# Linear attention: order of the mask and the maximum on VectorE, of the attention product and the query projections on TensorE

## The diff under test

On VectorE, the mask of tile n-4 moves from the head of the step to behind the statistics of n and n-2, and the maximum over the queries of n-2 moves ahead of the key and value statistics. On TensorE, the attention product of tile n-4 moves from ahead of the query projections of n-1 to behind them. No operation is added or taken away.

```diff
@@ VectorE, the work of one step
-                if st.has(4):
-                    n = st.n(4)
-                    dve.wait_ge(gram_ready, n + 1)
-                    after(dve, att_ready, n)
-                    nc.vector.tensor_tensor(gram[:], p_out[:, D:D + P], k.const("gram"), ALU.mult).then_inc(
-                        gram_masked, 1)
                 if st.has(0):
                     n, s = st.n(0), st.slot(0)
                     if st.starts(4):
...
                     nc.vector.bn_stats(stats[:], row(k.x, n)).then_inc(ln, 1)
                 if st.has(2):
                     n, s = st.n(2), st.slot(2)
+                    q3 = p_q[s][:].rearrange("p (h k) -> p h k", k=QK)
+                    dve.wait_ge(q_ready, n + 1)
+                    nc.vector.tensor_reduce(qmax[:], q3, AX.X, ALU.max).then_inc(max_ready, 1)
                     dve.wait_ge(kv_ready, n + 1)
 
                     nc.vector.bn_stats(kvstats[:, 0:6], p_kv[:, 0:QK])
...
                     nc.vector.bn_aggr(mv[:], stats[:]).then_inc(mv_ready, 1)
+                if st.has(4):
+                    n = st.n(4)
+                    dve.wait_ge(gram_ready, n + 1)
+                    after(dve, att_ready, n)
+                    nc.vector.tensor_tensor(gram[:], p_out[:, D:D + P], k.const("gram"), ALU.mult).then_inc(
+                        gram_masked, 1)
                 if st.has(2):
                     n, s = st.n(2), st.slot(2)
                     q3 = p_q[s][:].rearrange("p (h k) -> p h k", k=QK)
                     e3 = qexp[:].rearrange("p (h k) -> p h k", k=QK)
-                    nc.vector.tensor_reduce(qmax[:], q3, AX.X, ALU.max).then_inc(max_ready, 1)
                     hold(dve, kv_ln, n + 1)
@@ TensorE, the work of one step
                     t.then_inc(xt_ready, 1)
-                if st.has(4):
-                    n, s = st.n(4), st.slot(4)
-                    pe.wait_ge(gram_masked, n + 1)
-                    pe.wait_ge(v_ready, n + 1)
-                    nc.tensor.matmul(p_out[:, 0:D], gram[:], v[:, s, :], start=True, stop=True).then_inc(att_ready, 1)
                 if st.has(1):
                     n = st.n(1)
...
                     project_q(0)
                     project_q(1).then_inc(q_ready, 1)
+                if st.has(4):
+                    n, s = st.n(4), st.slot(4)
+                    pe.wait_ge(gram_masked, n + 1)
+                    pe.wait_ge(v_ready, n + 1)
+                    nc.tensor.matmul(p_out[:, 0:D], gram[:], v[:, s, :], start=True, stop=True).then_inc(att_ready, 1)
                 if st.has(3):
```

## What the kernel has to compute

```python
# x: (T=16, B=128, E=256) as this block reads it; 16 query heads of width K=64
q = (x @ Wq.T + bq).reshape(T, B, H, K)
k = layer_norm(x @ Wk.T + bk, k_gamma, k_beta)
v = layer_norm(x @ Wv.T + bv, v_gamma, v_beta)
s = jnp.cumsum(jnp.einsum('tbk,tbd->tbkd', k, v), axis=0)
s = s * jax.lax.rsqrt(jnp.arange(1, T + 1))[:, None, None, None]
qn = jnp.mean(jax.nn.softmax(q, axis=-1), axis=2)
attn = jnp.einsum('tbk,tbkd->tbd', qn, s)
# x = x + attn(layernorm(x))
```

## Baseline

| what | us |
|---|---|
| median of 3 runs (lowest, highest) | 1031.56 (1030.9, 1035.53) |
| profiled execution: its own time | 1027.1 |
| profiled execution: span | 1025.4 |
| mean granted TensorE clock, share of full speed | 0.925 |
| busy TensorE / VectorE / ScalarE / GpSimd | 871.5 / 556.6 / 393.2 / 287.2 |

### One profiled run, no edit

One profiled execution on the slowest core, in us unless ns is written; L12 is line 12 of the kernel. 1 busy time (PEld: TensorE's weight loads), 2 busy tenths in 40 slices (PEclk: granted clock), 3 DMA queues, 4 the chain that ended last, 5 costly groups with the idle time before them and its releaser, 6 DMA issues. The chain is left out here.

```text
span 1025.4 us, 22889 instructions
## 1 busy us (share of the span) xinstructions
PE 871.5 (85%) x7649; PEld 649.9 (63%) x7650; DVE 556.6 (54%) x1409; ACT 393.2 (38%) x1108; POOL 287.2 (28%) x454
## 2 busy tenths in 40 slices
PE   4888856999999734999999499999995599999985
PEld 2444424777777633999999367777773366666663
DVE  3999973555555532343433255545541467777753
ACT  1444431445444410212121033434332367776752
POOL 1666641111110342000000222111202454444321
PEclk9999975999999756999999799999998899999986
DMA  5796003000000011111112400000000000000000
GB/s 173 269 377 206 15 21 103 10 14 8 12 8 2 1 42 62 37 36 36 36 36 67 144 17 12 17 10 10 5 1 16 5 13 9 19 20 18 14 12 31
DMA packets 37873, 49.78 MB, mean 49 GB/s; under 512 B 4852, under 2 KB 32404, under 8 KB 37688
## 3 DMA queue, kind: packets, MB, share of 16 engines
q1 hardware_dynamic: 34312, 40.07, 11.8%
q0 software_dynamic: 2640, 7.21, 2.1%
q10 hardware_dynamic: 864, 1.76, 0.5%
HBM read 36.68 MB, written 12.33 MB: 48 GB/s over the span
## 5 line engine op out<-in xcount | busy, mean ns | idle before, releaser
L782 DVE TENSOR_REDUCE a_smax<-a_p_s 128x4 f32<-128x512 f32 x128 | 82.0, 683 | 53.5 <-PE a_p_s L900 53.5
L790 DVE TENSOR_SCALAR a_q_t<-a_p_q,constants,a_q_bias 128x128 f32<-128x128 f32 x128 | 43.8, 405 | 99.8 <-PE a_p_q L854 99.8
L715 ACT ACTIVATE a_prob<-a_p_s 128x512 f32<-128x512 f32 x128 | 66.1, 602 | 68.6 <-PE a_p_s L961 68.6
L1290 PEld LDWEIGHTS e_p_h<-e_xs_t,e_w_now 128*128 128x128 f32 x736 | 87.3, 195 | 2.0 <-issue 0.9
L1290 PE MATMUL e_p_h<-e_xs_t,e_w_now 128*128 128x128 f32 x736 | 87.5, 278 | 0.5 <-issue 0.5
L1276 PE MATMUL e_p_y<-w,e_hidden_t 128*128 x368 | 83.2, 379 | 0.0
L170 POOL TENSOR_SCALAR a_rstd<-a_mv 128x1 f32<-128x1 f32 x32 | 6.1, 189 | 250.9 <-DVE a_mv L805 250.9
L1276 PEld LDWEIGHTS e_p_y<-w,e_hidden_t 128*128 128x128 f32 x368 | 68.1, 190 | 8.6
L1212 ACT ACTIVATE e_hidden_t<-e_p_h,e_b_now 128x128 f32<-128x128 f32 x92 | 26.3, 369 | 112.1 <-PE e_p_h L1290 112.1
L1228 DVE TENSOR_SCALAR e_hidden_t<-e_p_h,e_b_now 128x128 f32<-128x128 f32 x92 | 25.9, 344 | 73.7 <-PE e_p_h L1290 73.7
L525 PE MATMUL l_p_q<-l_wq,l_xn_t 128*128 128x512 f32 x128 | 61.4, 603 | 0.0
(11 more groups left out here) (263 smaller groups left out, 2010.3 us busy)
## 6 DMA issues: line engine op xcount, KB each, us to landing
w<-in_w_w SPq DMA_DIRECT2D x16, 1024.0 KB, 13.0
tokens_by_expert<-l_zero SPq DMA_DIRECT2D x23, 128.0 KB, 3.3
e_xs<-tokens_by_expert SPq DMA_DIRECT2D x23, 128.0 KB, 2.0
experts_output<-e_y POOLq DMA_DIRECT2D x23, 128.0 KB, 2.0
x<-in_x_seq SPq DMA_DIRECT2D x4, 512.0 KB, 5.2
x_by_sequence<-x SPq DMA_DIRECT2D x16, 128.0 KB, 1.7
x<-x_by_sequence SPq DMA_DIRECT2D x4, 512.0 KB, 6.3
out<-p_result SPq DMA_DIRECT2D x16, 128.0 KB, 1.7
```

What stands on the lines that cost most here:

```text
L715: nc.scalar.activation(prob[:, i, :], p_s[i][:], ACT.Exp).then_inc(exp_ready, 1)
L782: nc.vector.tensor_reduce(smax[:, i, 0:4], halves(p_s[i][:]), AX.X, ALU.max).then_inc(max_ready, 1)
L790: t = nc.vector.tensor_scalar(q_t[:, half, parity], p_q[:, half * P:(half + 1) * P], k.const("parity")[:, parity:parity + 1], q_bias[:, ha ...
L1290: t = nc.tensor.matmul(o, w1_now[:, s, i, j * P:(j + 1) * P], xs_t[:, i, :], start=i == 0, stop=i == KD - 1)
```

## Timing with the edit

The edit cost 1.0% of the run time.

The changed kernel takes 1041.87 us (median, 1037.31 to 1047.53) against 1031.51 for the kernel before (1028.16 to 1035.53): a ratio of 1.010, 95% interval 1.0074 to 1.0125. It is slower, by about 10 us.

The account below looks back on a forecast made before the run. VectorE was taken to set the pace; 4.0 us from slow steps plus 0.25 for the mask's wait, less 0.4 for the delayed L504, left 3.9: 1031.56 - 3.9 = 1027.7 us, range 1024.5 to 1031.0.

Parts of the forecast that it names:

- VectorE sets the pace: Between 100 and 120 us VectorE is busy 19.38 us of 20, TensorE 17.21; time saved per tile on VectorE should reach the end.
- The failed step: On TensorE, the attention product (0.70 us) moves into 0.93 us idle before L557, ending near 112.3, before L504 at 112.87.
- The strongest way to a slower time: Attention product too late, L504 waits 0.5 us in each of 13 steps: 1036 us; slower by over 0.5% given chance 0.07.
- VectorE's reordering gains: On VectorE, every step was to take 7.6 us, saving 0.61 us in about 6.5 steps, 4.0 us in all.
- two losses: In VectorE's 8.23 us step: 0.23 us idle before the mask, and L499 taking 0.63 us instead of 0.41.
- 6.5 slow steps: Steps from reciprocal to reciprocal of 8.23 us, alternating with 7.62; about 6.5 of the 13 from 35.2 to 137.4 us.
- The collision with GpSimd: VectorE's L499 starts inside GpSimd's L367 and takes 0.63 us; ahead of it, as expected after the change, 0.41.
- The 0.23 us ahead of the mask: VectorE idle before L455, laid to L575's product ending at 98.75; ready work put ahead was to remove it.
- The two small terms at the stage's end: 0.25 us won from the mask's wait at 137.88; 0.4 us lost where the last query projection delays L504.
- The delayed statistics of the rows cost nothing: Later row statistics from VectorE hurt nothing, since GpSimd is in L371 until about 100.84 anyway.

## Afterwards

### Why the prediction was wrong

Forecast was 1027.7 us, a small gain; measured were 1041.87, a loss of 10.

**Main cause.** The change puts the attention product of tile n-4 behind the query projections on TensorE, so it ends 4.46 us after these start (99.16 to 103.62) instead of 0.17 us after (107.83 to 108.00). ScalarE may write the values of tile n-2 only once that product has read the slot they share (two slots, four tiles in flight), and the exponential, on which VectorE's next sum depends, stands behind that write in ScalarE's list. In the changed kernel ScalarE waits 24.9 us for the product in 14 waits and VectorE 14.4 us for the exponential in 14; the 15 steps from the first to the last reciprocal take 127.5 us instead of 116.8. With the finished values in a buffer of their own, all else as changed, the kernel took 1028.48 us; with TensorE's new order alone it took 1040.94.

**VectorE sets the pace: right before the change, no longer after it.** It was busy 19.38 of 20 us before and 17.72 after. The pace passed to a ring through TensorE and ScalarE of 8.92 or 8.50 us per step.

**The failed step: the attention product was to move into the 0.93 us that TensorE idles before L557, at no cost as long as it ended before L504, the add into x, wants it.** The product did fit there on TensorE, and L504 (L506 after) never waited for it in a steady step: it starts at 104.74, 1.12 us behind the product's end. But the forecast listed only one reader of that product's semaphore, the add into x on VectorE. There is a second, ScalarE's L401, the centring of the values, in a line that the diff doesn't show, and it had only 1.90 us of slack (product done at 108.00, L401 at 109.90), while the move delays the product by about 4. The strongest way to a slower time was therefore sought in the right place, a product that comes too late, but at the wrong engine: 1036 us by a wait of L504, where the wait was ScalarE's. Nor was there anything to win: TensorE did not set the pace, and its 0.93 us were a wait for VectorE. With VectorE's new order alone the kernel took 1028.92 us, with TensorE's as well and the buffer 1028.48.

**VectorE's reordering gains: right in direction, too large in size.** Forecast was about 4 us, from two losses, together 0.61 us, in 6.5 slow steps. With VectorE's new order alone the kernel took 1028.92 us (ratio 0.9976, 0.9953 to 0.9998, only just clear of noise), and in the trace the 15 steps fell by 116.76 - 114.42 = 2.3 us. The trace of the kernel before has six slow steps, not 6.5, and the last four of them fell only from 8.23 to about 7.95 us, not to 7.6. The collision with GpSimd is gone: the row normalisation that took 0.63 us takes 0.39 to 0.41 in every step, and with TensorE's new order and the buffer as well 0.40 to 0.42 in every step but one (0.46). The 0.23 us ahead of the mask is mostly still there: the mask started 0.48 us after the reciprocal, and with the mask moved away, the statistics that now head the step start 0.41 us after it in one step of two and 0.17 in the other, with an idle time that the profile lays to "issue", as it did for the mask. The forecast had laid that gap to the product of keys and queries. That holds in the one slow step that stands ahead of the loop, in the unrolled part, where the profile names that product:

```profile
35.70 0.29 DVE L455 TENSOR_TENSOR l_gram<-l_p_out,constants 128x128 f32<-128x128 f32 x1 [0.26 <-PE l_p_out L575]
```

With VectorE's new order alone that step did fall as forecast, from 8.23 to 7.63 us. The other slow steps are those that begin a turn of the two-step loop. So in the loop the mask was not waiting for its product, or not for it alone; the likeliest reading is that the turn of the loop takes this time whatever operation stands at its head, but no run took the loop away. The two small terms at the stage's end came out otherwise as well: the step in which L504 was to lose 0.4 us to the last projection took 7.00 us with the buffer in place against 7.07 before, and the one behind it, where 0.25 us was to be won, 6.89 against 7.29.

**The delayed statistics of the rows cost nothing: right, but not because GpSimd is busy until then.** They come after the maximum, and in the changed kernel GpSimd, done with the probabilities, stood 0.44 us for them in one of the steps (to 109.89). But none of the kernels with VectorE's new order showed a steady wait of VectorE on GpSimd.

**What stands behind a wait waits too.** The Trainium skill, in "Perfetto Trace Analysis", section "Sequencer Loop", has each engine instruction wait in its engine's queue for its semaphores; that agrees with ScalarE in the changed kernel, which in one step stood 1.78 us ahead of L401 for the product, while the input of the exponential behind it was complete 0.92 us before the product ended (102.70 against 103.62).

### What to carry to other kernels

Before an operation is moved later, look up every wait on the semaphore that it raises, on all engines and outside the diff, the ones that only free a buffer above all; for each, set the time at which the wait is reached now against the time at which the operation would end. A wait that the profile doesn't show is a wait with slack, not a wait that isn't there, and what stands behind it in that engine's list is delayed with it. Where such a dependency only guards a buffer, a second buffer filled by a later operation moves the wait to an engine that has time (here 24.9 us became 0.5).

A gap that the profile lays to "issue" at the head of a loop's body stayed here when the operation there was moved (0.23 us before, 0.16 after); don't count such a gap as won.

### What the runs showed of the hardware

An operation of VectorE on 128x256 fp32 in SBUF (subtract and multiply by row values) takes 0.41 us by itself. In the kernel before it was started inside a GpSimd tensor operation in six tiles, 0.05 to 0.38 us after that one's start, took 0.49 to 0.83 us, and ended 0.15 or 0.16 us after that one's end each time; the longest:

```profile
56.90 0.73 POOL L367 TENSOR_TENSOR l_v<-l_v,l_v_shift 128x256 f32<-128x256 f32 x1
56.95 0.83 DVE L499 TENSOR_SCALAR l_xn<-x,l_mv,l_rstd 128x256 f32 x1
```

The Trainium skill, "SBUF — State Buffer", section "Who interferes with whom", counts `tensor_scalar` among the VectorE operations that can take the pair of ports shared with GpSimd, and says that whoever issues first holds the pair for its whole instruction while the other is blocked. The trace agrees in that the end hangs on GpSimd's end and not on the operation's own start. What comes after GpSimd's end is shorter than 0.41 us, though, so either not all of it was held back or GpSimd's ends, which are rough in the profile, lie too late; no run decides between the two.

The step that begins a turn of the two-step loop is about 0.3 us longer than the other where VectorE sets the pace (7.94 against 7.63 or 7.65 us, in two kernels), and about 0.4 in the ring through TensorE and ScalarE (8.92 against 8.50). That the loop's turn is the cause is the likeliest reading and not shown.
